# A two-layer graph kernel: first pass of the first edge stage written apart, x loaded straight into the sums

**Profile.** How to read it: one execution, slowest core, us unless ns; L and a number is a source line. 1 busy time by engine, 2 the same in 40 slices (tenths; PEclk the granted TensorE clock), 3 DMA queues, 4 the chain that set the end, 5 groups by cost and what they waited for, 6 DMA issues and landing times.

```text
span 1270.0 us, 42881 instructions
## 1 busy us (share of the span) xinstructions
PE 1109.4 (87%) x11073; PEld 958.6 (75%) x11085; DVE 1137.0 (90%) x3196; ACT 989.7 (78%) x3140; POOL 854.7 (67%) x916
## 2 busy tenths in 40 slices
PE   0499999999999999998588689999999999999994
PEld 0387777787878877887477578888888888888884
DVE  6699999999999999999899558888888998889996
ACT  4788888888888888774488557777778888888994
POOL 6777767776766667660577577777777777767750
PEclk9999999999999999999799989999999999999997
DMA  3344444444444444440366533355454555556676
GB/s 91 84 98 102 100 99 96 97 99 95 94 96 92 92 93 93 90 94 14 127 259 250 202 82 78 79 114 126 95 115 114 125 117 121 120 124 139 164 161 148
DMA packets 272231, 145.33 MB, mean 114 GB/s; under 512 B 189361, under 2 KB 240689, under 8 KB 272148
## 3 DMA queue, kind: packets, MB, share of 16 engines
q1 hardware_dynamic: 237172, 116.23, 33.8%
q0 software_dynamic: 25088, 25.74, 12.8%
q10 hardware_dynamic: 9888, 2.41, 0.9%
HBM read 104.55 MB, written 38.89 MB: 113 GB/s over the span
## 4 chain that ended last, share of the span: by engine, by line
DVE 30%; issue 24%; PE 12%; ACT 9%; POOL 9%; DVEq 6%; SPq 5%; DMA 3%; ACTq 0%; POOLq 0%
POOL rows L523 9%; PE ps_y L586 8%; DVE msg L895 6%; DVE acc L944 5%; DVE masked L880 4%; DVE hot L916 3%; ACT twice L715 3%; SPq L435 3%; ACT scratch L697 3%; ACT scratch L682 2%; DVE sums L1079 2%; PE ps_w L602 2%; DVEq L970 2%; DMA rows<-h_dram,idx 1%; PE ps_t L575 1%
## 5 line engine op out<-in xcount | busy, mean ns | idle before, releaser
L586 PE MATMUL ps_y<-w,masked 128*128 128x256 f32 x3136 | 723.6, 384 | 30.8 <-DVE msg L895 28.5
L586 PEld LDWEIGHTS ps_y<-w,masked 128*128 128x128 f32 x3136 | 582.8, 191 | 127.1 <-DVE msg L895 52.1
L523 POOL DMA_INDIRECT rows<-in_x,idx x392 | 383.9, 979 | 170.5 <-issue 126.8
L523 POOL DMA_INDIRECT rows<-h_dram,idx x392 | 379.8, 969 | 133.3 <-issue 126.0
L944 DVE TENSOR_TENSOR acc<-ps_w,acc 128x128 f32 (+2 forms) x784 | 264.3, 337 | 30.3 <-PE ps_w L602 7.8
L880 DVE TENSOR_TENSOR masked<-ps_t,mask 128x512 f32<-128x512 f32 x392 | 267.5, 683 | 21.6 <-PE ps_t L575 19.1
L895 DVE COPY_PREDICATED msg<-sel,ps_y 128x256 f32<-128x256 uint8 x588 | 257.4, 438 | 28.4 <-DVE msg L895 18.8
L602 PE MATMUL ps_w<-msg,hot 128*128 128x64 bf16 x2176 | 214.6, 193 | 8.0 <-DVE acc L944 8.0
L715 ACT ACTIVATE twice<-rows,shift,rstd 128x128 f32<-128x128 f32 x392 | 161.5, 482 | 76.9 <-DVE shift L871 69.8
L602 PE MATMUL ps_w<-low,hot 128*128 128x64 bf16 x2176 | 214.4, 192 | 0.0
L602 PE MATMUL ps_w<-rest,hot 128*128 128x64 bf16 x2176 | 214.3, 193 | 0.0
(11 more groups left out here) (99 smaller groups left out, 1103.8 us busy)
## 6 DMA issues: line engine op xcount, KB each, us to landing
mask<-mask_dram SPq DMA_DIRECT2D x784, 64.0 KB
x_dram<-acc SPq DMA_DIRECT2D x49, 256.0 KB, 2.0
h_dram<-shown SPq DMA_DIRECT2D x49, 256.0 KB, 2.0
x_part<-in_x SPq DMA_DIRECT2D x97, 128.0 KB
dense<-x_dram SPq DMA_DIRECT2D x42, 256.0 KB
out<-dense SPq DMA_DIRECT2D x42, 256.0 KB
rows<-in_x,idx POOLq DMA_INDIRECT x392
rows<-h_dram,idx POOLq DMA_INDIRECT x392
```

What stands on the lines that cost most here:

```text
L523: nc.gpsimd.indirect_dma_start(out=rows[:, s.u, t], out_offset=None, in_=table, in_offset=bass.IndirectOffsetOnAxis(ap=idx[:, s.u, t:t + 1 ...
L586: mm = pe.matmul(ps_y[s.u % 2][:, t].rearrange("e b o -> e (b o)"), masked[:, s.u % 2, p, t * P:t * P + P], weights(p), start=(p == 0), st ...
```

**Starting point.**

- time, median of 3 (lowest to highest): 1270.31 us (1270.28 to 1270.95)
- the profiled execution: 1271.76 us, span 1270.0 us
- busy in the span: VectorE 1137.0 us (90%), TensorE 1109.4 us (87%), ScalarE 989.7 us (78%), GpSimd 854.7 us (67%)
- granted TensorE clock, mean: 0.981
- data moved: 145.33 MB, mean 114 GB/s

**Reference program.**

```python
h = jnp.maximum(_layernorm(x, axis=-1), 0.0)          # x: 50000 x 64, f32
x = x + _L0_gnn_ref(h, L0_gnn_weight, ...)            # 50000 edges, 16 edge types
h = jnp.maximum(_layernorm(x, axis=-1), 0.0)
x = x + _L1_gnn_ref(h, ..., weight, w_comp, h_bias, loop_weight)

# _L0_gnn_ref, for each type r, then summed by destination:
msg = msg + h_src * (etypes == r)[:, None] @ weight[r]
out = jax.ops.segment_sum(msg, dst, num_segments=N)
# _L1_gnn_ref: the same with W = einsum('rb,bio->rio', w_comp, weight), then relu(sum + h_bias + x @ loop_weight)
```

**Modification.** The first pass of the first edge stage is written apart and begins without waiting for the count of passes. The index table is loaded first; the first four quads gather by its columns directly. x is loaded by DMA into `acc` itself, two quads past the one whose window is added, so the zeroing of `acc` (but for its tail) and VectorE's adding of x go. The preparation is divided: places, a test, sources and bias, and the count of passes are made on VectorE after its first four steps, and the second layer's weights behind the middle stage. The test (`find_early`) looks whether a window reaches past the x that is loaded by then; if one does, the first pass adds its windows to a spare place, and a further pass does the adding.

```diff
+        X_AHEAD = 2
+        LOADED = QUADS - 1 - X_AHEAD
...
+            L = layers[layer]
+            if layer == 0:
+                passing(0)
+            with eng.Fori(1 - layer, load_passes(eng, kind, layer)) as k:
+                eng.wait_ge(L.start, k + layer)
+                passing(k)
...
-            sp.dma_start(drow[:], dst_rows.rearrange("q (t e) -> q t e", e=P)).then_inc(edges_in, 16)
-            sp.dma_start(type_r[:], type_rows).then_inc(edges_in, 16)
+            sp.dma_start(src_i[:], src_cols).then_inc(src_in, 16)
...
+                first = s.n * (T * D)
                 if not s.fixed or s.n < NF // T:
-                    sp.dma_start(x_part[:, s.u],
+                    sp.dma_start(acc[:, bass.ds(first, T * D)].rearrange("p (t d) -> p t d", d=D),
...
                         if s.had(RING):
                             for h in range(2):
                                 sp.wait_ge(L.rows_in[s.u][h], s.uses(8 * T, ago=1))
                                 sp.sem_inc(held["sp"], 1)
-                        sp.dma_start(idx[:, s.u], index[:, bass.ds(s.n * T, T)]).then_inc(L.idx_in[s.u], 16)
+                            sp.dma_start(idx[:, s.u], index[:, bass.ds(s.n * T, T)]).then_inc(L.idx_in[s.u], 16)
...
-                    if layer == 0 and m.live:
-                        if m.had(RING):
-                            sp.wait_ge(L.x_added, m.count(ago=RING))
-                            sp.sem_inc(held["sp"], 1)
+                    if x_too and m.live:
                         x_load(L, m)
...
-            nc.gpsimd.memset(acc[:, 0:HALF_ACC], 0.0).then_inc(acc_zero, 1)
+            nc.gpsimd.memset(acc[:, NF * D:DUMP + WC], 0.0).then_inc(tail_zero, 1)
...
+                    direct = s.fixed and s.n < RING
+                    if not direct:
+                        pool.wait_ge(L.idx_in[s.u], s.copies(16))
...
+                        at = index[:, s.n * T + t:s.n * T + t + 1] if direct else idx[:, s.u, t:t + 1]
                         nc.gpsimd.indirect_dma_start(
...
-            pool.wait_ge(ready, 1)
-            gathers(layers[0], 0, x)
...
+            pool.wait_ge(src_in, 16)
+            gathers(layers[0], 0, x, src_i)
...
-            rest_acc = acc[:, HALF_ACC:]
-            act.activation(rest_acc, zero[:, 0:1].broadcast_to([P, rest_acc.shape[1]]), ACT.Copy).then_inc(acc_zero, 1)
-            act.wait_ge(ready, 1)
...
+            def find_early():
+
+
+                dve.wait_ge(ahead_made, len(WINDOWS) + 1)
+                done(dve.tensor_tensor(wide[:], low_i[:], ahead[:], ALU.subtract))
+                done(dve.tensor_reduce(widest[:], wide[:], AX.X, ALU.max))
+                done(dve.tensor_scalar(early[:], widest[:], 1, None, ALU.is_ge))
...
+                done(dve.tensor_tensor(passes0[0:1], passes[0:1], early[0:1], ALU.add))
...
+            between = (make_places, find_early, make_sources, count_passes)
...
-                def add_x(s):
-                    dve.wait_ge(L.x_in[s.u], s.uses(16))
-                    if s.fixed and s.n == NF // T:
-                        dve.wait_ge(L.x_tail, (s.past + 1) * 16)
-                    before = s.back(X_LAG)
-                    if before.live:
-                        dve.wait_ge(L.added, before.count(each=T))
-                    if s.had(1):
-                        dve.wait_ge(L.x_added, s.count(ago=1))
-                    to = acc[:, bass.ds(s.n * (T * D), T * D)]
-                    dve.scalar_tensor_tensor(to, x_part[:, s.u].rearrange("p t d -> p (t d)"), first_pass[:, 0:1],
-                                             to, ALU.mult, ALU.add).then_inc(L.x_added, 1)
...
+                def wait_for_x(s):
+
+                    last = s.fixed and s.n >= LOADED
+                    x_of = Step((QUADS - 1) // RING, (QUADS - 1) % RING, QUADS) if last else s.back(-X_AHEAD)
+                    dve.wait_ge(L.x_in[x_of.u], x_of.uses(16))
+                    if last:
+                        dve.wait_ge(L.x_tail, 16)
...
-                    if lx:
-                        add_x(x_of)
                     if lm:
                         split_rest(picked)
                     if lw:
+                        if first_pass:
+                            wait_for_x(won)
...
+                    if first_pass and s.fixed and s.n < len(between):
+                        between[s.n]()
...
-            dve.wait_ge(const_in, 16 * 9)
-            for c in range(NB):
-                to = w1 if c == 0 else wt
-                done(dve.tensor_tensor(to[:], v1[:, c].unsqueeze(1).broadcast_to([P, 2 * B, D]),
-                                       comp[:, :, c:c + 1].broadcast_to([P, 2 * B, D]), ALU.mult))
-                if c:
-                    done(dve.tensor_tensor(w1[:], w1[:], wt[:], ALU.add))
...
+            for c in range(NB):
+                to = w1 if c == 0 else wt
+                if c:
+                    dve.wait_ge(w1_made, 2 * c - 1)
+                dve.tensor_tensor(to[:], v1[:, c].unsqueeze(1).broadcast_to([P, 2 * B, D]),
+                                  comp[:, :, c:c + 1].broadcast_to([P, 2 * B, D]), ALU.mult).then_inc(w1_made, 1)
+                if c:
+                    dve.wait_ge(w1_made, 2 * c)
+                    dve.tensor_tensor(w1[:], w1[:], wt[:], ALU.add).then_inc(w1_made, 1)
```

More of the change, by code:

```diff
@@ L73, in uses, with copies @@
         return (self.turn + self.past * per_pass + (1 - ago)) * each
+    def copies(self, each):
+        per_pass = (self.total - self.u - 1) // RING
+        return (self.turn + self.past * per_pass) * each
 def window(s):
@@ L128, in two_layer_rgcn @@
     LAST = (NT - 1) * D
+    DUMP = (NT + WIN - 1) * D
     assert R == A * B and A == 4 and ET % T == 0 and D * 2 == P
@@ L167, in two_layer_rgcn @@
         span = sb("span", [P, 2, ET], I32)
-        wide = sb("wide", [P, ET], I32)
         widest = sb("widest", [P, 1], I32)
         passes = sb("passes", [P, 1], I32)
+        passes0 = sb("passes0", [P, 1], I32)
+        early = sb("early", [P, 1], I32)
+        early_f = sb("early_f", [P, 1])
+        dump = sb("dump", [1, 2], I32)
+        next_off = sb("next_off", [1, QUADS, T], I32)
         off0 = sb("off0", [1, QUADS, T], I32)
@@ L197, in two_layer_rgcn @@
         rows = sb("rows", [P, RING, T, D])
-        x_part = sb("x_part", [P, RING, T, D])
-        first_pass = sb("first_pass", [P, 1])
+        spare = sb("spare", [P, 2, NG * D])
         sums = sb("sums", [P, RING, NG])
@@ L219, in two_layer_rgcn @@
         shown = sb("shown", [P, RING, NG * D])
+        low_f = dense[:, 0, 0:ET]
+        wide = dense[:, 1, 0:ET].bitcast(I32)
+        ahead = dense[:, 2, 0:ET].bitcast(I32)
         square_of_x1 = rows[:].rearrange("p (i r) t d -> p i (r t d)", i=2)
@@ L225, in two_layer_rgcn @@
         last_x1 = [shown[:, r] for r in range(RING)]
-        last_x1 += [x_part[:, 2 * r:2 * r + 2].rearrange("p i t d -> p (i t d)") for r in range(2)]
+        last_x1 += [spare[:, r] for r in range(2)]
         last_x1 += [w0[:].rearrange("k p b o -> k (p b o)")]
@@ L237, in two_layer_rgcn @@
         src_in = sem("src_in")
-        acc_zero = sem("acc_zero")
-        zero_made = sem("zero_made")
+        tail_zero = sem("tail_zero")
         made = sem("made")
+        types_in = sem("types_in")
+        drow_in = sem("drow_in")
+        mask_made = sem("mask_made")
+        lohi_made = sem("lohi_made")
+        ident_made = sem("ident_made")
+        is_b_made = sem("is_b_made")
+        ahead_made = sem("ahead_made")
+        src_h_made = sem("src_h_made")
+        w1_made = sem("w1_made")
         c_dve = sem("c_dve")
@@ L344, in load_passes @@
         def load_passes(eng, kind, layer):
-            count = passes1 if layer else passes
-            return nc.values_load(count[0:1, 0:1], engines=[kind], min_val=1, max_val=-(-NT // WINDOWS[0][1]) + layer,
+            eng.wait_ge(ready, 1)
+            count = passes1 if layer else passes0
+            return nc.values_load(count[0:1, 0:1], engines=[kind], min_val=1, max_val=-(-NT // WINDOWS[0][1]) + 1,
                                   skip_runtime_bounds_check_because="a span of node tiles over WIN")
@@ L357, in group_dram, with layer_passes @@
             return table[bass.ds(n * (NG * P), NG * P), :].rearrange("(t p) d -> p t d", p=P)
-        def pass_start(eng, L, k):
-            eng.wait_ge(L.start, k + 1)
+        def layer_passes(eng, kind, layer, passing):
+            L = layers[layer]
[4 more added lines that the diff above has]
+                passing(k)
         block = ctx.enter_context(nc.Block())
@@ L418, in edge_loads, with step @@
             def edge_loads(L, layer, index):
-                passes_r = load_passes(sp, mybir.EngineType.SP, layer)
-                def step(s):
+                def step(s, x_too):
                     if s.live:
@@ L448, in step @@
                     if c.live:
+                        if c.fixed and c.n == 0 and layer == 0:
+                            sp.wait_ge(is_b_made, B)
```

(198 more changed lines are left out.)

30 lines of the change are left out of this document (11 added, 19 removed).

**Outcome.** Change in run time: +40.6%.

The changed kernel takes 1787.19 us (1785.83 to 1787.5), against 1270.63 us before: 1.4059 times, 95% interval 1.4043 to 1.4076. The profiled execution has a span of 1785.2 us.

A forecast was written before the change was run, and what follows sets the result against it. The prediction took VectorE to set the first edge stage's pace, with preparation holding up its start. It summed 1270.3 - 19 (earlier start) - 23.5 (shorter quads) + 4 (given back) = 1231.8 us, predicting 1231, range 1220 to 1243.

The forecast's parts named there:

- that jump: After the first edge stage's first pass: passes that aren't needed are jumped past, priced within the 3 us given back.
- The rival: First edge stage: test finds a window ahead of loaded x, stage runs again, some 550 us, near 1780; slower 0.03.
- The earlier start: Before the first edge stage: first gather at 7.5 us instead of 26.5, fifth quad's reciprocal at 43, 19 us earlier.
- The shorter quads: First edge stage: without adding x VectorE takes 0.25 us less a quad, 23.5 us over 94 quads, 3 given back.
- The moved weights: Second layer's weights behind the middle stage: fit where VectorE waits 8.7 us and more; 1 us for what sticks out.

**Why the prediction was wrong.**

The main cause of the slower time is one surplus pass over all edges of the first edge stage, 553 us of 1787. The first pass now stands ahead of the loop, and the loop over further passes goes from 1 to the count of passes. That count is one here, but the loop runs its body before it compares, so it makes a further pass even so. With a branch ahead of the loop, taken only for a count above one, the kernel took 1236.0 us where it took 1787.2; the branch alone gives back 551 us. With one added to the count and no branch it took 1789.1 us, as long as without: for counts of one and two the body runs once. Whether the chip or the tool that builds the loop leaves out a first compare, no run shows.

**The step that failed.** The prediction held that the passes that aren't needed are jumped past, and priced that jump within 3 us that it took off the gain. No jump took place: the loop ran the body of a whole pass, 553 us, for a count that asked for none. The old code could not have shown it: its loop went from 0 to a count of at least one, so its body was wanted once in any case. By moving the first pass out, the change made a loop that may be wanted no time at all, and nothing in the diff handles that.

**The rival.** The prediction named a second run of the stage, ending near 1780 us, as the strongest way to slower, and that time was right to 7 us. But the second run was to come from the test: a window that reaches past the x loaded so far, held unlikely as sorted destinations lag behind the loads. The test did say no, since the kernel with the branch found a count of one on the chip; whether for that reason, no run shows. So the rival hit the time by luck: any second run of the stage costs some 550 us, whatever starts it, and the cause at work it did not name. All of slower had a chance of 0.03.

**The earlier start, forecast at 19 us.** In the kernel with the branch the fifth quad's reciprocal comes at 47.7 us, before at 62.0: 14.3 us. The forecast let the first gather start at 7.5 us, when the index table has landed, and left the 35.5 us from there to the fifth reciprocal as they were. Neither held: the gather came at 10.75, and 37.0 us passed behind it. The table landed by some 3.5 us (issued at 0.78, 2.7 us to landing), but GpSimd prepared constants until 7.0, and then stood for 3.74 us with no wait that the profile shows; why, stays open. These rows are the first gather and the fourth and fifth reciprocal with the branch, and then the fourth before:

```profile
10.75 1.11 POOL L569 DMA_INDIRECT rows<-in_x,src_i  x1 [3.74 <-issue]
...
38.38 0.18 DVE L965 RECIPROCAL rstd<-std 128x4 f32<-128x4 f32 x1
...
47.72 0.17 DVE L965 RECIPROCAL rstd<-std 128x4 f32<-128x4 f32 x1
```

```profile
57.15 0.18 DVE L865 RECIPROCAL rstd<-std 128x4 f32<-128x4 f32 x1 [2.55 <-ACT std L706]
```

Up to the fourth quad the start was still 18.8 us earlier; 4.5 us were lost on the way to the fifth. There the preparation put between the first steps holds the pipeline up: VectorE counts the passes from 39.7 to 44.7 us and only then chooses products, and TensorE waits 5.43 us for that choice before its third set of products. These rows of the kernel with the branch are the first operation of the count and the first choice behind it, TensorE's first three sets of products, and the busy time around the hole:

```profile
39.72 0.54 DVE L933 TENSOR_TENSOR dense<-span 1x392 int32<-1x392 int32 x1
...
44.99 0.44 DVE L995 COPY_PREDICATED msg<-sel,ps_y 128x256 f32<-128x256 uint8 x1 [0.28 <-DVE passes L953]
```

```profile
31.26 5.06 PE L630 MATMUL ps_y<-w,masked 128*128 128x256 f32 x16
...
36.59 3.62 PE L630 MATMUL ps_y<-w,masked 128*128 128x256 f32 x16
...
47.02 5.77 PE L630 MATMUL ps_y<-w,masked 128*128 128x256 f32 x16 [5.43 <-DVE msg L995]
```

```profile
32.00:38.00 6.00, 6.00 (x26) 5.07 (x26) 5.66 (x16) 4.93 (x26) 4.48 (x6) 1.00 0.55 105
...
42.00:46.00 4.00, 0.00 (x0) 0.00 (x0) 3.45 (x13) 1.94 (x13) 3.08 (x4) 0.80 0.14 26
46.00:50.00 4.00, 2.98 (x7) 2.47 (x8) 3.93 (x14) 1.43 (x4) 2.95 (x4) 0.50 0.17 26
```

**The shorter quads, forecast at 23.5 us less 3.** From the fifth reciprocal to the last addition of a window the kernel before took 548.8 us (62.02 to 610.80), the one with the branch 527.3 (47.72 to 575.06): 21.4 us less. With an addition of the same size put back for each quad the kernel took 1256.5 us, 20.5 more than with the branch alone, so VectorE's adding of x accounts for nearly all of it. This term stands. The end of the stage before, and the middle stage's first reduction:

```profile
609.82 0.98 DVE L944 TENSOR_TENSOR acc<-ps_w,acc 128x256 f32 x2 [0.49 <-PE ps_w L602]
...
611.43 0.69 DVE L1079 TENSOR_REDUCE sums<-acc 128x8 f32<-128x512 f32 x1 [0.41 <-DVE first_pass L1015]
```

**The moved weights, forecast at 1 us lost.** From the middle stage's first reduction to VectorE's first masking in the second edge stage took 120.7 us before and 119.8 with the branch, so nothing was lost: the last of the 15 operations on the weights ended at 695.5 us, and the masking, which waited for TensorE in both, started at 698.5:

```profile
694.79 0.69 DVE L1173 TENSOR_TENSOR w<-w,wt 128x512 f32<-128x512 f32 x1
...
698.49 1.29 DVE L980 TENSOR_TENSOR masked<-ps_t,mask 128x512 f32<-128x512 f32 x2 [2.13 <-PE ps_t L619]
```

**The sum.** The spans of the kernel before and of the one with the branch differ by 1270.0 - 1234.8 = 35.2 us: 14.3 + 21.4 from the first pass, less 3.0 for the longer way into the middle stage (3.6 us against 0.6), plus 2.4 from there to the end. The prediction's own sum was 19 + 23.5 - 4 = 38.5 us. Its priced terms missed by up to 5 us each and partly in opposite directions, so that the 1236.0 us with the branch lie inside its range of 1220 to 1243. What it left unpriced, the body of the loop, was nearly sixteen times the gain (553 against 35.2 us).

**What to carry to other kernels.**

When a first round is taken out of a loop, ask what the loop does with a count of zero: here it ran its body once, and 553 us went into a pass that nobody asked for. A surplus pass that adds nothing shows in the count of a group of instructions: 784 gathers where one pass has 392. Price control flow as the work behind it, not as a jump, until a row shows that it is skipped.

**What the runs showed of the hardware.**

TensorE's clock fell where the change opened a hole. In the kernel with the branch TensorE was busy all of 32 to 38 us, did nothing from 42 to 46, and the granted clock was 0.80 in that stretch and 0.50 in the next, the level of 1.2 GHz. The 16 products before the hole took 3.62 us at a granted clock of 1.00, the 16 behind it 5.77. In the kernel before, the filling of the pipeline (45 to 73 us) had a granted clock of 1.00 throughout. But that figure alone does not tell how long a set takes: TensorE's first set of 16 products took 5.06 us with the branch and 5.08 before, with 1.00 in both. One slow set came in either kernel; the hole brought a second. An early start is worth less when the engine behind it must pause: here 18.8 us at the fourth quad became 14.3 at the fifth.

The way past an untaken pass was not free: VectorE's gap before the middle stage was 3.62 us with the branch, against 0.40 where the pass had run. The load of the count lies in it too; where the loop was entered directly, the whole gap was 0.67 us. The Trainium skill, "Runtime: NRT & Kernel Launch", section "Instruction fetch mechanics", says that a taken branch to a target outside the engine's instruction window makes the engine wait for a fetch. The trace agrees with that: all that the DMA queues carried in the 3.62 us (575.06 to 578.68) are two packets of instructions:

```profile
DMA packets 2, 0.02 MB, mean 7 GB/s; under 512 B 0, under 2 KB 0, under 8 KB 0
q8 instruction: 1, 0.02, 1.5%
q14 instruction: 1, 0.01, 0.9%
```

In the gap of 0.40 us there is no packet. With the addition put back the gap was 3.69 us, with three packets, all of instructions. The view does not say which engine a packet was for, so how much of the gap is the fetch stays open.
